# Four stacked graph layers: the adjacency's bytes go to TensorE directly, and two engines narrow the loaded pieces in turn

**Trace summary.** How to read it: one execution, slowest core, us unless ns; L and a number is a source line. 1 busy time by engine, 2 the same in 40 slices (tenths; PEclk the granted TensorE clock), 3 DMA queues, 4 the chain that set the end, 5 groups by cost and what they waited for, 6 DMA issues and landing times.

```text
span 2134.7 us, 26724 instructions
## 1 busy us (share of the span) xinstructions
PE 2054.7 (96%) x10489; PEld 1492.8 (70%) x10560; DVE 1399.2 (66%) x2196; ACT 1441.2 (68%) x1754; POOL 25.3 (1%) x44
## 2 busy tenths in 40 slices
PE   5789999999989999999999999999999999999998
PEld 4678885555545555545545488888888888888887
DVE  6787673000052424424348899999999999999664
ACT  5765677555565555565564668788888888787973
POOL 0000121000000000000000000000000000000000
PEclk9999999999999999999999999999999999999999
DMA  8898335011221122320138554354443545352200
GB/s 317 297 370 291 133 119 197 20 40 33 67 79 50 46 74 62 126 77 30 60 68 332 154 206 166 146 184 147 170 170 138 181 144 193 107 221 77 99 20 10
DMA packets 102686, 289.35 MB, mean 136 GB/s; under 512 B 45216, under 2 KB 52128, under 8 KB 86048
## 3 DMA queue, kind: packets, MB, share of 16 engines
q1 hardware_dynamic: 96320, 276.10, 37.9%
q10 hardware_dynamic: 6240, 11.54, 1.6%
HBM read 245.63 MB, written 33.58 MB: 131 GB/s over the span
## 4 chain that ended last, share of the span: by engine, by line
PE 89%; DVE 5%; ACT 2%; issue 2%; DMA 2%; POOL 0%; SPq 0%; DVEq 0%; ACTq 0%; POOLq 0%
PE ps L1758 40%; PE ps L1669 31%; PE ps L1554 7%; PE ps L1686 6%; PE ps L1728 2%; DMA work<-in_x 1%; PE ps L1638 1%; ACT work L623 1%; DMA feat<-in_adj 1%; ACT big L623 1%; DVE acc L1108 0%; DVE stat L1145 0%; PE ps L1612 0%; DVE stat L1309 0%; PE ps L1600 0%
## 5 line engine op out<-in xcount | busy, mean ns | idle before, releaser
L623 ACT ACTIVATE work<-big 128x1024 bf16<-128x1024 uint8 x440 | 461.7, 1053 | 314.6 <-PE ps L1669 305.0
L1669 PE MATMUL ps<-work,feat 128*128 128x512 bf16 x3001 | 661.8, 380 | 8.2 <-DVE feat L1232 4.6
L1669 PEld LDWEIGHTS ps<-work,feat 128*128 128x128 f16 x3072 | 300.9, 98 | 365.8 <-issue 6.9
L1758 PE MATMUL ps<-big,work 128*128 128x257 f32 x2048 | 450.9, 381 | 4.9 <-ACT work L956 4.9
L1758 PE MATMUL ps<-big 128*128 128x257 f32 x2048 | 451.0, 381 | 2.2 <-ACT big L956 2.1
L1758 PEld LDWEIGHTS ps<-big,work 128*128 128x128 f32 x2048 | 388.4, 190 | 60.8 <-issue 4.8
L1758 PEld LDWEIGHTS ps<-big 128*128 128x128 f32 x2048 | 389.5, 190 | 58.6 <-ACT big L956 3.0
L1554 PE MATMUL ps<-feat,work 128*128 128x256 f16 x2048 | 228.7, 274 | 16.0 <-DVE work L1170 8.9
L1554 PEld LDWEIGHTS ps<-feat,work 128*128 128x128 bf16 x2048 | 199.3, 98 | 44.4 <-DVE work L1170 12.2
L948 ACT ACTIVATE big<-feat,uv_sb 128x512 f32<-128x512 f32 x256 | 163.3, 711 | 20.8 <-PE ps L1758 20.8
L948 ACT ACTIVATE work<-feat,uv_sb 128x512 f32<-128x512 f32 x256 | 163.4, 713 | 15.7 <-PE ps L1758 15.0
(11 more groups left out here) (161 smaller groups left out, 1363.9 us busy)
## 6 DMA issues: line engine op xcount, KB each, us to landing
big<-in_adj_t SPq DMA_DIRECT2D x64, 1024.0 KB, 4.9
feat<-in_adj SPq DMA_DIRECT2D x56, 1024.0 KB, 6.9
work<-in_adj_t SPq DMA_DIRECT2D x86, 512.0 KB, 6.3
feat<-in_adj_t SPq DMA_DIRECT2D x42, 512.0 KB, 6.2
h_spill<-work SPq DMA_DIRECT2D x32, 512.0 KB, 3.6
feat<-h_spill SPq DMA_DIRECT2D x32, 512.0 KB, 4.7
x_spill<-work SPq DMA_DIRECT2D x24, 512.0 KB, 2.6
work<-x_spill SPq DMA_DIRECT2D x16, 512.0 KB, 4.0
```

The costliest lines, as they stand in the source:

```text
L623: return nc.scalar.activation(out_, in_, ACT.Copy, **kw)
L1669: ins = mm(ps[:, bank + f, :], parts[:, j, h, f * P:(f + 1) * P], stage[:, g % STAGES, jj, :], start=(fresh and h == 0), stop=(end and h = ...
L1758: ins = mm(ps[:, 4 * s + t, 0:YW], quads[k % RING][:, jj, t * P:(t + 1) * P], Yb[:, j, s, :], start=(j == 0), stop=(j == NT - 1), skip_gro ...
```

**Timings so far.**

- measured time, median of 3: 2139.5 us
- profiled execution: its time / span: 2136.79 us / 2134.7 us
- PE busy: 2054.7 us, 96%
- DVE busy: 1399.2 us, 66%
- ACT busy: 1441.2 us, 68%
- HBM read / written: 245.63 MB / 33.58 MB

**Reference program.**

```
# x: 4096x256 f32; adj: 4096x4096 f32 of zeros and ones; F = 256
h = relu(layernorm(x)); A = adj + I; dinv = rsqrt(A.sum(1))      # layer 0
x = x + leaky_relu((A * dinv * dinv.T) @ concat(h[:2048] @ Wr, h[2048:] @ Wd) + bias)
h = relu(layernorm(x))                                           # layer 1; gc(g, adj, W) = concat(g, adj @ g) @ W
x = x + relu(gc(relu(gc(h, adj, W1)), adj, W2))
h = relu(layernorm(x))                                           # layer 2
x = x + relu(((d * A * d.T) @ h) @ W.T + b)                      # A = adj + I
h = relu(layernorm(x))                                           # layer 3: attention over the edges, scores +e and -e
x = x + elu(concat(softmax(mask(e)) @ h, -softmax(mask(-e)) @ h) @ wtrans)
```

**Patch.**

`adj8` gets a second view, `adj_units`, of the same bytes as 8-bit floats (float8e4): bytes 0, 1 and 2 are then 0, 1 and 2 units of 2^-9. Every product of passes 0 to 3 takes its adjacency operand from that view, as stationary operand in layer 0 and as moving operand later; the other operand stays fp16. The unit is divided out in `y_inv` and in the evacuation's scale. The staging buffers, their casts (`stage_pair`, `stage_rest`, `stage_groups`) and their semaphores go; TensorE waits for the diagonal's semaphore itself, and waits that stood on staging (`panel_ready`) stand on finished products (`group_done`). In the load the casts to bytes, three of four by ScalarE before, are done by the two engines in turn.

```diff
+        adj_units = words(big, 0, N * NT // 4).bitcast(f8).rearrange("p (j n) -> p j n", j=NT)
-        stage = words(work, 2048, 2048).bitcast(bf16).rearrange("p (s j n) -> p s j n", s=STAGES, j=PANELS)
-        stage0 = words(work, 4096, PANELS * CH).bitcast(bf16).rearrange("p (s j n) -> p s j n", s=2, j=PANELS)
...
         def by_act(g):
-            return g % 4 != 3
+            return g % 2 == 0
         def casts_of(n):
-            return n // 4 * 3 + n % 4 + 1 if by_act(n) else n // 4 + 1
+            return n // 2 + 1
...
-                    sp.wait_ge(panel_ready, staged(3) + (NC - 1) * GROUPS + 8)
+                    sp.wait_ge(group_done, staged(3) + (NC - 1) * GROUPS + 8)
                     for s in range(2):
                         load_row0(s)
...
-            pool.wait_ge(panel_ready, staged(4))
+            pool.wait_ge(group_done, staged(4))
...
-            def stage_rest(lo, hi):
-                for m in range(lo, hi):
-                    i, j = rest[m]
-                    if m == 2:
-                        act.wait_ge(cast_dve, NC * GROUPS // 4)
-                    wait(act, rest_used, m - STAGES + 1)
-                    copy(stage[:, m % STAGES, :, :], adj8[:, j:j + PANELS, i * CH:(i + 1) * CH]).then_inc(rest_staged, 1)
...
-                def stage_groups(c, lo, hi, l=l):
...
-                        wait(act, group_done, n - (STAGES - 1))
-                        copy(stage[:, g % STAGES, :, :],
-                             adj8[:, g * PANELS:(g + 1) * PANELS, bass.ts(c, CH)]).then_inc(panel_ready, 1)
...
-                    copy(T_sb[:, k:k + 2, :], ps[:, 2 * s:2 * s + 2, :]).then_inc(evac_done, 1)
+                    copy(T_sb[:, k:k + 2, :], ps[:, 2 * s:2 * s + 2, :], scale=1.0 / UNIT).then_inc(evac_done, 1)
...
                     act.wait_ge(half_saved, 4)
+                    act.wait_ge(cast_dve, casts_of(NC * GROUPS - 1))
                     copy(part_moved, part0).then_inc(part3_moved, 1)
...
-                ch.link(nc.vector.tensor_scalar(y_inv, g_pow, 2.0 ** -6, None, ALU.mult))
+                ch.link(nc.vector.tensor_scalar(y_inv, g_pow, 2.0 ** -6 / UNIT, None, ALU.mult))
...
-            def stage_pair(n, pair):
-                i, j = pair
-                dve.wait_ge(diag_done, (i + 1) * TPC)
-                wait(dve, blk_used, n - 1)
-                nc.vector.tensor_copy(stage0[:, n % 2, :, :], adj8[:, j:j + PANELS, i * CH:(i + 1) * CH])\
-                  .then_inc(blk_staged, 1)
...
-                                     tile[:, jj, t * P:(t + 1) * P], parts[:, j0 + jj, h, :],
+                                     adj_units[:, j0 + jj, i * CH + t * P:i * CH + (t + 1) * P], parts[:, j0 + jj, h, :],
...
-                pe.wait_ge(blk_staged, n + 1)
+                pe.wait_ge(diag_done, (pair[0] + 1) * TPC)
                 pe.wait_ge(split_done, pair[1] + PANELS)
...
-                pe.wait_ge(rest_staged, m + 1)
+                pe.wait_ge(diag_done, NT)
...
-                    pe.wait_ge(panel_ready, c * GROUPS + (staged(l) + g + 1))
+                    if g == 0 and l in (1, 3):
+                        pe.wait_ge(diag_done, c + (NT + 1 if l == 1 else NT + NC + 1))
...
-                                         stage[:, g % STAGES, jj, :], start=(fresh and h == 0),
+                                         adj_units[:, j, c * CH:(c + 1) * CH], start=(fresh and h == 0),
```

More of the change, by code:

```diff
@@ L26, in gnn_stack @@
               w_att_t, a_att, w_trans, out):
-    f32, f16, bf16, u8, u16, i32 = (mybir.dt.float32, mybir.dt.float16, mybir.dt.bfloat16,
-                                    mybir.dt.uint8, mybir.dt.uint16, mybir.dt.int32)
+    f32, f16, bf16, f8, u8, u16, i32 = (mybir.dt.float32, mybir.dt.float16, mybir.dt.bfloat16, mybir.dt.float8e4,
+                                        mybir.dt.uint8, mybir.dt.uint16, mybir.dt.int32)
     ALU, ACT, AX = mybir.AluOpType, mybir.ActivationFunctionType, mybir.AxisListType
@@ L38, in gnn_stack @@
     GROUPS = NT // PANELS
-    STAGES = 4
     NQ = 6
@@ L49, in gnn_stack @@
     SC = 2048.0
+    UNIT = 2.0 ** -9
     BIG = 2.0 ** 127
@@ L206, in gnn_stack @@
         y0_out = sem("y0_out")
-        rest_staged, rest_used = sem("rest_staged"), sem("rest_used")
+        rest_used = sem("rest_used")
         part3_moved = sem("part3_moved")
@@ L210, in gnn_stack @@
         diag_done = sem("diag_done")
-        blk_staged, blk_used, half_saved = sem("blk_staged"), sem("blk_used"), sem("half_saved")
+        blk_used, half_saved = sem("blk_used"), sem("half_saved")
         deg_done = sem("deg_done")
@@ L219, in gnn_stack @@
         scaled_ready, hi_split, split_done = sem("scaled_ready"), sem("hi_split"), sem("split_done")
-        panel_ready, group_done = sem("panel_ready"), sem("group_done")
+        group_done = sem("group_done")
         own_in, own_added = sem("own_in"), sem("own_added")
@@ L321, in tiles_done @@
             return sum(min(TPC, max(0, step - first)) for first in H0_AT)
-        def staged_at(c, g):
-            return [(first_pair[c] + m, pair) for m, (pair, at) in enumerate(zip(pairs[c], pair_times(c))) if at[0] == g]
         def used_from(c, lo, hi):
@@ L494, in _ @@
                     reload(l, NC - 2)
-                    sp.wait_ge(panel_ready, staged(4))
                     sp.wait_ge(group_done, staged(4))
@@ L736, in ht_copy @@
                 if c == 0:
-                    act.wait_ge(panel_ready, staged(4))
+                    act.wait_ge(group_done, staged(4))
                 act.wait_ge(ht_ready, c + 1)
@@ L790, in post, with chunk @@
                               .then_inc(hi_ready, 1)
-                def chunk(c, s, cc_prev, last=False, staged=4):
-                    stage_groups(c, staged, 12)
-                    stage_groups(c, 12, 14)
+                def chunk(c, s, cc_prev):
                     if cc_prev is not None:
                         post_std(c - 1)
-                    stage_groups(c, 14, 16)
-                    if cc_prev is not None:
                         post(c - 1, 1 - s, cc_prev, (0, 1))
-                    if not last:
-                        stage_groups(c + 1, 0, 2)
-                    if cc_prev is not None:
                         post(c - 1, 1 - s, cc_prev, (2, 3))
-                    if not last:
-                        stage_groups(c + 1, 2, 4)
                     evac(c, s)
@@ L810, in _ @@
                     c = NC - 1
-                    act.wait_ge(diag_done, NT)
-                    stage_rest(0, 1)
                     load_roots(c)
-                    stage_rest(1, 2)
                     for t in range(TPC):
                         y0_hi(c, t)
-                        if t % 2 == 1:
-                            stage_rest(2 + t // 2, 3 + t // 2)
                     act.wait_ge(half_saved, 4)
+                    act.wait_ge(cast_dve, casts_of(NC * GROUPS - 1))
                     copy(part_moved, part0).then_inc(part3_moved, 1)
-                    done = 4
@@ L823, in stage_next @@
[L823 to L838, removed]
+                    for c in range(NC):
+                        leaky(c, range(TPC))
@@ L839, in _ @@
                         post_std(c)
[L840 to L843, removed]
+                        post(c, c % 2, c // 2, range(TPC))
                 elif l == 2:
[L846 to L851, removed]
@@ L852, in _ @@
-                    stage_groups(1, 0, 4)
+                    for j in range(NT):
+                        split_hi(j)
                     evac(0, 0)
                 else:
-                    chunk(0, 0, None, staged=8 if l == 1 else 7)
+                    chunk(0, 0, None)
                 if l > 0:
                     for c in range(1, NC):
-                        chunk(c, c % 2, (c - 1) // 2, last=c == NC - 1)
-                if l == 2:
-                    stage_groups(0, 0, 4, l + 1)
+                        chunk(c, c % 2, (c - 1) // 2)
@@ L868, in _ @@
                 if l == 2:
-                    stage_groups(0, 4, 6, l + 1)
-                if l == 2:
                     act.wait_ge(wa_rows_ps, 1)
@@ L876, in _ @@
                     post(NC - 1, 1, H - 1, (0, 1))
-                if l == 2:
-                    stage_groups(0, 6, 7, l + 1)
                 if l == 3:
@@ L1199, in _ @@
                             means(e)
-                    if c > 0:
-                        for m, pair in staged_at(c, g):
-                            stage_pair(m, pair)
                     dve.wait_ge(cast_act if by_act(g) else cast_dve, casts_of(n))
@@ L1356, in post @@
                         if l == 2:
-                            dve.wait_ge(panel_ready, c * GROUPS + (staged(l) + GROUPS))
+                            dve.wait_ge(group_done, c * GROUPS + (staged(l) + GROUPS))
                         dve.wait_ge(diag_done, NT if l == 0 else NT + NC)
@@ L1546, in _, with pair_product @@
             pe.wait_ge(consts_ready, 3)
```

(10 more changed lines are left out.)

**Effect.** Run time stayed within half a per cent, down by 0.49%.

The changed kernel takes 2128.83 us, the median of 5 runs (2126.32 to 2130.75), against 2139.11 us for 5 runs of the kernel before: a ratio of 0.9951, 95% interval [0.9939, 0.9964], 10.3 us less. Its profiled execution (2130.75 us) was the slowest of the five, and that of before (2136.79 us) lay under its median, so the two traces show only 5.7 us between their spans (2134.7 and 2129.0 us). Places in them are compared, not the spans. The load ended later than the 213 us given above: before, the last chunk's count began on VectorE at 231.55 us.

A forecast was written before the change was run, and what follows sets the result against it. The prediction took TensorE to bound the kernel, busy 96% of the span. Its terms of 7, 3 and 1 us summed to 11 us, so 2139.5 - 11 = 2128.5; it predicted 2128 us, range 2115 to 2139.

The forecast's parts named there:

- the 213 us given above: The load, the first 213.5 us, which was said to hold most of TensorE's idle time, 49 us together.
- TensorE bounds the kernel: Whole kernel: TensorE busy 96% of the span, so ScalarE's 440 staging copies, 461.7 us, vanish almost wholly off the path.
- A byte operand streams as fast as the bf16 one: All adjacency products: bytes were taken to stream as fast as bf16, so the products keep their time.
- The forecast's 220 ns apiece: Passes 1 to 3: a 512-column product ends every 220 ns, 661.8 us over 3,001, with 8.2 us idle before them.
- The rival of 2147 us: Products: bytes against fp16 run 2% slower, costing 18 us, for about 2147 us; chance of a slower kernel 0.10.
- The load gives 7 us: Load: 7 us of 19 us idle not at the start, as DMA idles less and early products await no staged pair.
- ring slots that come free earlier: Load: fewer casts on VectorE and ScalarE free ring slots earlier, so DMA idles less; part of the 7 us.
- VectorE loses 49.4 us of casts: Load: VectorE loses 72 staging casts of 689 ns, 49.4 us, and gains 32 narrowing casts of 685 ns, 22 us.
- Pass 2's first chunk gives 3 us: First chunk of pass 2: ScalarE no longer mixes staging with splitting features, saving 3 of 4.6 us of waiting.
- Evacuations: Evacuations no longer queue behind staging copies, saving 1 us.
- The sum of 11 us: Whole kernel: the load's 7 us, pass 2's 3 us and the evacuations' 1 us, taken from 2139.5 us.

**Why the prediction was right, and where a step of it missed.**

The main cause: while the adjacency loads, TensorE's early products no longer wait for VectorE to widen each pair of panels to bf16. Before, both engines stepped through the pairs together, and each of the last three 512-column chunks of the load took 27.0 to 27.3 us; with the bytes read directly they take 24.6, 24.6 and 25.2 us, and the first two are 224 products back to back. The load ended 6.9 us sooner (the cast with which VectorE hands over the last chunk's degree counts began at 224.67 us instead of 231.55), and the kernel went from 2139.11 to 2128.83 us. With the bytes read in the early products alone, every later pair still widened by ScalarE and the narrowing casts in turn, it took 2128.64 us against 2137.59 for the kernel before, ratio 0.9956; with the early pairs alone widened again in the changed kernel it took 2143.52 us, ratio 1.0028.

Point by point:

- *TensorE bounds the kernel, and ScalarE's 461.7 us of staging copies are off the path.* Right in the main; between the load and pass 1 (the first pass with the adjacency as moving operand) they weighed 1.5 us, as told below. With these copies kept after the load nearly the whole gain remained, and the time from the first weight load of pass 1 to the end was 1803.5 us with them, 1803.4 before, and without them 1803.4 (narrowing three to one) and 1806.0 (the changed kernel, in its slowest execution).
- *A byte operand streams as fast as the bf16 one.* Right: 274 ns a product before and 276 after as stationary operand, 380 and 380 ns as the moving one, and from the first weight load of pass 1 to that of pass 2 it was 282.3 us before (331.33 to 613.61) and 282.2 after (322.97 to 605.19). The forecast's 220 ns apiece divided 661.8 us by the 3,001 products that the trace recorded, of 3,072; after, with all of them recorded, it is 218 ns. The Trainium skill, "TensorE: Matmul & The Clock Gate", section "Weight-path perf modes — Fast Weight Load (FWL) and DoubleRow", says that fp8 without its two-row mode runs at bf16 speed; these rows agree, and no run here used that mode. The rival of 2147 us, a slower mixed product, didn't come about.
- *The load gives 7 us.* The size came out, 6.9 us, but in part by luck, and the reason given was wrong in part. It named ring slots that come free earlier, with the load mostly paced by DMA, and a waiting early product as one item among others. The narrowing casts in turn give nothing: with three of four left to ScalarE the time was 2125.90 us against 2137.59, ratio 0.9950, and in the profiled executions the load then ended 10.35 us sooner than before (221.20 against 231.55), not 6.9. Put alone into the kernel before they cost 8.6 us (2146.20 against 2137.59, ratio 1.0036). There a narrowing cast of 0.69 us stands ahead of a widening one that TensorE waits for, and the last three chunks took 85.0 us in place of 81.3. These 3.7 us are not the whole: the load ended 9.35 us later, and the other 5.6 us came ahead of these chunks, in stretches where the granted clock was lower too (0.91 and 0.89 up to 107 us). No run parts the two.
- *VectorE loses 49.4 us of casts.* True, and worth nothing that could be seen by itself. With all 72 casts made but read by nothing the time was 2127.13 us against 2136.66, ratio 0.9946, and the last three chunks took 75.4 us, the same as without the casts. With the wait for each pair kept but the cast cut to 8 columns (170 ns) it was 2129.23 us, ratio 0.9965, a middle chunk took 26.1 us, and the last three took 78.3. With the full cast waited for, in the kernel before, they took 81.3. So of the 2.5 us of a middle chunk the bare hand-over is 1.5 us, and the rest goes with the cast's length while TensorE waits for it. These lengths are from one profiled execution of each kernel.
- *Pass 2's first chunk gives 3 us, since ScalarE no longer mixes two duties.* Missed. The wait there was 4.33 us before and 4.24 us after: it is TensorE's first wait for the split features. Before, ScalarE had ended its two staging copies at 611.89 us and stood idle for 0.73 us until VectorE gave it the first features to split, so the copies were not in the way. One further wait of 0.22 us went.
- *Evacuations (ScalarE's copies of finished sums out of PSUM) give 1 us.* Missed. TensorE's wait for them was 2.6 us in both traces.
- Not foreseen: the products between the load and pass 1 no longer wait for ScalarE's widened pairs either. From the last count cast to pass 1 it was 99.8 us before and 98.3 us after, and 1.5 us is all that this phase gave. The other kernels agree: 99.8 and 100.2 us where ScalarE widens these pairs, 98.3 to 98.6 where the bytes are read.

The sum of 11 us came near 10.3 us partly by luck: through one term of the right size (7), whose reason held only in part, two terms that were nothing (4), and a term of 1.5 us that was left out; the remainder, 10.3 less 8.4, is about 2 us, which the traces don't place: the median and the single profiled executions differ by as much.

**What to carry to other kernels.**

Read an idle time of the bounding engine as a loop: here TensorE, VectorE and TensorE again stepped through pairs with a two-deep buffer, and the cost showed at the chunk's seams, where VectorE's order put other work between two hand-overs. The time that a helper engine saves counts only inside such a loop: 49 us of casts outside it cost nothing that can be measured, and the same casts inside it, with TensorE waiting for each, went with most of the 10 us. When a change has two halves, time each alone; one of these was worth the whole gain, and the other cost 8.6 us without it.

**What the runs showed of the hardware that was not expected.**

The granted clock early in the load was lower in each kernel with the narrowing casts in turn. In the first two stretches of 53 us it was 0.95 and 0.92 after, 0.95 and 0.92 with bytes in early products only, 0.91 and 0.89 with the casts in turn alone, and 0.95 and 0.89 with the early pairs widened; with three of four casts on ScalarE it was 1.00 and 0.99 (before), 1.00 and 0.97 (changed), 0.97 and 1.00 (casts unread), and 1.00 and 0.94 (hand-over of 8 columns). The last of these had a deep fall too, 0.67 from 50 to 60 us, so the casts in turn are not needed for one. In the changed kernel's worst stretch, 50 to 60 us, it was 0.66, part of the time at the lower of the two levels, 1.2 GHz, after a stretch in which TensorE was busy 6.14 of 10 us (columns: stretch, length, busy us and instructions of TensorE, its weight load, VectorE, ScalarE and GpSimd, granted clock, DMA share, GB/s):

```profile
40.00:50.00 10.00, 6.14 (x40) 4.76 (x39) 9.06 (x32) 6.72 (x13) 0.00 (x0) 1.00 0.98 361
50.00:60.00 10.00, 8.71 (x37) 6.96 (x37) 8.24 (x28) 6.85 (x15) 0.00 (x0) 0.66 0.87 294
```

In the same 10 us the kernel before was hardly busier, 6.60 us, and it kept 1.00 in the next. This is one profiled execution of each kernel, and no run was made to tell cause from chance.

What the lower clock costs can be read from the 192 early products just before 151 us. In the changed kernel they took 24.04 us, with a granted clock of 0.81 and 0.85 from 120 to 130 and from 130 to 140 us; with bytes in the early products only, at 1.00 in both, they took 21.13 us. The chain of waits, changed kernel first:

```profile
126.93 24.04 PE ps L1471 x192
```

```profile
127.88 21.13 PE ps L1555 x192
```

The products of the features early in the load cost 4.4 us more than before (128 of them, 430 ns for 392). So a part of the 14.8 us of idle time that the changed kernel saved went back to a lower clock. That may be a part of why it was no further than the kernel before at 151 us; no run shows it alone.

The Trainium skill, "TensorE: Matmul & The Clock Gate", section "HAM oscillation — how this bites in real kernels", describes a kernel whose TensorE falls back to the lower clock each time it has stood idle for data; the changed kernel's rows are in keeping with that, but they don't show why the kernels with casts in turn had it more. The lower clock may be why the changed kernel's load ended 3.5 us later than that of the variant with three of four casts on ScalarE; between their ratios, 0.9951 and 0.9950, no difference can be seen.
